# Two graph layers on one core: all scores of a pair in one step, hops within one turn, a loop of two turns

## The chip, the cores and the metric

The kernel runs on one core of one Trainium2 chip. The metric is the device time of one execution in microseconds, the lower the better. The core has a TensorE (PE; its weight loads are shown apart as PEld), a VectorE (DVE), a ScalarE (ACT), a GpSimd (POOL) and a SyncE (SP), which issues the DMAs. Each engine works through its own list of instructions in order and waits at semaphores for the others.

## The reference, cut to what matters

The input is 128 graphs of 128 nodes with 256 features, and an adjacency matrix for each. Two layers follow each other, A and B.

```python
# layer A (8 heads of width 32)
q, k, v = x @ Wq.T + bq, x @ Wk.T + bk, x @ Wv.T + bv
scores  = where(adj == 0, -16384, q_h @ k_h.T)          # per graph and head, 128 x 128
pros    = softmax(scores)
z = v_h
for _ in range(4):                                       # four hops
    z = 0.9 * pros @ z + 0.1 * v_h
x = layernorm(x + z) * gamma + beta
# layer B
nx  = layernorm(x); q, k, v = nx @ wq + bq, ...
att = softmax(q_h @ k_h.T / sqrt(32) + bias(adj)) @ v_h  # bias: 0.1 or minus infinity
x1  = x + att @ wo + bo
out = x1 + gelu(layernorm(x1) @ w1 + b1) @ w2 + b2       # 256 -> 1024 -> 256
```

## The kernel before, in words

Two graphs make a pair; there are 64 pairs. All that is done for a pair is cut into named steps, and the text `ORDER` lists every step once with a lag: `qA/0` is the projection to queries in layer A, for the pair that entered in this turn; `z0/1` is the first hop, for the pair that entered one turn earlier. Lags go up to 3, so a turn works on four pairs at once. `run` walks the list 67 times: 4 turns of the head are written out, turns 4 to 63 are a hardware loop (`Fori`) whose body is one turn, and 3 turns of the tail are written out, the steps of pairs that don't exist being left out. Each engine takes from the list, in its order, what it has to do. The order is thus written out by hand, and each engine's queue is that order.

The steps, with TensorE's part of them:

- `qA kA vA qB kB vB o u0`..`u3`: products of a 256x256 block, each number split into a high and a low part, so 12 matmuls of 128x256 a step (`by_parts`, L328, from `project`, `values`, `output`, `up`). `d0 d1`: 24 such matmuls each (`down`, L444).
- `sA0 sA1 sB0 sB1`: the scores of one graph, 8 heads (`scores`, L365 to L376). Head h sits in 32 rows of the array, and four heads run beside each other. The profile shows a step as 16 matmuls. The result lies in `score_ps`, four banks of 512 columns, of which one graph fills columns 0 to 255. A step waits until the DVE has read the scores of the step before it (`SCORE_ORDER`).
- `mA00` and so on: the DVE adds the mask to four heads' scores and takes their maxima (`maxima`, L579 to L590); `e..`: ACT's exponentials (`exps`, L476); `r..`: the DVE's reciprocals of the sums; `w..`: POOL multiplies (`normalise`, L731).
- `pA00` and so on: 4 transposes of probabilities (`turn_probs`, L382), emptied by ACT (half 0) or the DVE (half 1) into `probsT`.
- `z0`..`z3`: a hop (`hop`, `mix`, L390), shown as 32 matmuls with 32 columns of the array each; ACT copies the result into `zT` (L493). `h0`..`h3`: 4 transposes of `zT` (`turn_back`, L410), from which the DVE makes `z` for the next hop (L613). `pv`: the product with the values in layer B, of the form of a hop.
- `tB tC`: 4 transposes before layer B's projections and before the MLP (L338).
- SP: `lt` loads x turned, `lx` loads x, `laA laB` load the adjacency, `st` stores a pair. POOL: `xs` splits x into parts, `xv` forms x + 0.1 v, `msA msB` masks, `i.` the roots of the layer norms, `g b1 b2` row products and sums.

All PE results but the scores go through a ring of four PSUM banks (`ring_ps`): a step takes the next bank and waits until the step four earlier has been emptied (`take`).

The loop's closing branch has line L237 in the profile:

```python
def run(eng, steps):
    for i in range(DEPTH + 1):
        steps(Body(i, G))
    with eng.Fori(DEPTH + 1, G) as i:
        steps(Body(i))
    for i in range(G, G + DEPTH):
        steps(Body(i, G))
```

Of the kernel before, what the change touches and what calls it, by code (L numbers as in the profile page):

```python
# [13 lines left out]
P = 128  # L14
H = 256
# [37 lines left out]
for _l in "AB":  # L53
    for _n in "qk":
        KINDS[f"{_n}{_l}"] = ("project", _n, _l)
    KINDS[f"v{_l}"] = ("values", _l)
    KINDS[f"la{_l}"] = ("load_adj", _l)
    KINDS[f"ms{_l}"] = ("masks", _l)
    for _b in range(GB):
        KINDS[f"s{_l}{_b}"] = ("scores", _l, _b)  # L60
# [27 lines left out]
class Body:  # L88


    def __init__(self, i, pairs=None):
        self.i, self.pairs = i, pairs
        self.names = [n for n in NAMES if self.runs(n)]
        self.counts = {}
# [13 lines left out]
    def second(self, name):  # L108

        return self.pairs is None or self.pair(name) > 0  # L110
# [14 lines left out]
def build(nc, x, xT, adj, WqT, bq, WkT, bk, WvT, bv, gamma, beta, ln1_g, ln1_b, ln2_g, ln2_b,  # L125
          wq, lbq, wk, lbk, wv, lbv, wo, bo, w1, b1, w2, b2, out):
    G = x.shape[0] // GB
    assert x.shape[1:] == (P, H) and x.shape[0] % GB == 0 and G > DEPTH + 2
# [6 lines left out]
    with ExitStack() as ctx:  # L135
# [46 lines left out]
        probsT = {l: sb(f"probsT_{l}", [P, GB, NH, P]) for l in "AB"}  # L182
        zT = sb("zT", [P, GB, C, P])
# [14 lines left out]
        w1_raw = probsT["A"][:, :, :, :].rearrange("p b h n -> p (b h n)").rearrange("p (c n) -> p c n", c=C)  # L198
        w2_raw = probsT["B"][:, :, :, :].rearrange("p b h n -> p (b h n)").rearrange("p (c n) -> p c n", c=FC)
# [54 lines left out]
        def _(sp):  # L254
# [12 lines left out]
            def steps(body):  # L267
                def load_turned(name):
                    if body.second(name):
# [3 lines left out]
                def load_adj(name, l):  # L273
                    if body.second(name):
# [3 lines left out]
                def load_x(name):  # L278
                    if body.second(name):
# [16 lines left out]
        def _(pe):  # L296
# [14 lines left out]
            def steps(body):  # L311
# [53 lines left out]
                def scores(name, l, b):  # L365
# [28 lines left out]
                def hop(name, k):  # L394
# [7 lines left out]
                    mix(name, z if k else v["A"], probsT["A"])  # L402

                def turn_back(name, k):
                    emptied(name, f"z{k}")
                    take(name)
                    for b in range(GB):
                        for c in range(C):
                            at = (b * C + c) * P
                            mm = pe.transpose(ring(name)[:, at:at + P], zT[:, b, c, :], ident[:, :])  # L410
                    mm.then_inc(s_full[name], 1)

                def attend(name):
# [4 lines left out]
                    mix(name, v["B"], probsT["B"])  # L418
# [35 lines left out]
        def _(act):  # L454
# [3 lines left out]
            def steps(body):  # L458
# [26 lines left out]
                def turn_probs(name, l, b, half):  # L485
                    if half == 0:
                        full(name)
                        act.activation(probsT[l][:, b, 0:HR, :], ring(name).rearrange("p (h n) -> p h n", h=HR),
                                       ACT.Copy).then_inc(s_out[name], 1)

                def hop(name, k):
                    full(name)
                    act.activation(zT[:, :, :, :], ring(name).rearrange("p (b c n) -> p b c n", b=GB, c=C),  # L493
# [23 lines left out]
        def _(dve):  # L517
# [31 lines left out]
            def steps(body):  # L549
# [9 lines left out]
                def edge_bias(name):  # L559
                    dve.wait_ge(s_adj["B"], 16 * (body.pair(name) + 1))  # L560
                    if body.second(name):
# [9 lines left out]
                def values(name, l):  # L571
                    if l == "A" and body.second(name):
# [3 lines left out]
                    dve.tensor_tensor(v[l][:, :, :], ring(name).rearrange("p (b n) -> p b n", b=GB),  # L576
                                      row[:, :].unsqueeze(1).to_broadcast([P, GB, H]), ALU.add).then_inc(s_out[name], 1)

                def maxima(name, l, b, half):  # L579
                    u = UNIT[l, b]  # L580
                    if half == 0:
                        dve.wait_ge(s_full[f"s{l}{b}"], body.count(name))
                        dve.wait_ge(s_mask[l], body.count(name))
                        wait_apart()
                    for r in range(HR):
                        h = half * HR + r
                        t = dve.tensor_tensor_reduce(probs[:, u, h, :], score_ps[:, r, half * P:(half + 1) * P],  # L587
# [15 lines left out]
                def turn_probs(name, l, b, half):  # L603
                    if half == 1:
                        full(name)
                        dve.tensor_copy(probsT[l][:, b, HR:NH, :], ring(name).rearrange("p (h n) -> p h n", h=HR))\
                           .then_inc(s_out[name], 1)

                def turn_back(name, k):
                    full(name)  # L610
                    ps = ring(name).rearrange("p (b n) -> p b n", b=GB)
                    if k < HOPS - 1:
                        dve.scalar_tensor_tensor(out=z[:, :, :], in0=v["A"][:, :, :], scalar=ALPHA / KEEP ** (k + 1), in1=ps,  # L613
                                                 op0=ALU.mult, op1=ALU.add).then_inc(s_out[name], 1)
                    else:
                        if body.second(name):
                            dve.wait_ge(s_x1, body.count(name, 1))
                        dve.wait_ge(s_xv, body.count(name))
                        dve.scalar_tensor_tensor(out=y[:, :, :], in0=ps, scalar=KEEP ** HOPS, in1=xv[:, :, :],
# [7 lines left out]
                def output(name):  # L627
                    full(name)
                    dve.wait_ge(s_x1b, body.count(name))
                    if body.second(name):  # L630
# [45 lines left out]
        def _(pool):  # L676
# [10 lines left out]
            def steps(body):  # L687
# [7 lines left out]
                def masks(name, l):  # L695
                    pool.wait_ge(s_adj[l], 16 * (body.pair(name) + 1))
                    if body.second(name):
# [12 lines left out]
                def split_x(name):  # L710
                    pool.wait_ge(s_xT, 16 * (body.pair(name) + 1))
                    if body.second(name):
# [8 lines left out]
                def shares(name):  # L721
                    if body.second(name):
                        pool.wait_ge(s_out["h3"], body.count(name, 1))
# [77 lines left out]
```

## Time and profile before

| | us |
|---|---|
| median of 3 runs | 2408.23 |
| lowest, highest | 2403.92, 2408.38 |
| the profiled execution's own time | 2406.89 |
| its span | 2405.3 |

| engine | busy us | share of the span |
|---|---|---|
| PE | 2318.2 | 96% |
| PE weight loads | 2165.6 | 90% |
| ACT | 1917.6 | 80% |
| DVE | 1738.8 | 72% |
| POOL | 1571.8 | 65% |

A busy PE counts the time in which any matmul is under way, and matmuls overlap: the next one starts before the last has ended. So how long a step holds the PE is read from the start of its first matmul to the start of the next step's first, and that is what the chain of waits lists as a step's time.

### The profile page before, as it was taken

What the parts mean: (1) busy time and instruction counts of PE and PEld (TensorE: products, weight loads), DVE (VectorE), ACT (ScalarE), POOL (GpSimd) and SP (SyncE); (2) the same over time, 40 slices, a digit from 0 to 9 for tenths busy, and PEclk for the clock granted to TensorE, in tenths of its full rate; (3) what the DMA queues carried; (4) which work ended last, traced back from release to release, by engine and by line L of the source; (5) the groups of instructions that cost most, each with busy time, mean ns of one, the idle gap of its engine ahead of it and who ended that gap; (6) DMA issues with size and microseconds to landing.
All of it is one profiled execution on the core that took longest, in us unless ns stands there. A gap on an engine that the chain in (4) does not pass through costs nothing.

```text
span 2405.3 us, 81001 instructions
## 1 busy us (share of the span) xinstructions
PE 2318.2 (96%) x29492; PEld 2165.6 (90%) x29492; DVE 1738.8 (72%) x7457; ACT 1917.6 (80%) x6462; POOL 1571.8 (65%) x1610
## 2 busy tenths in 40 slices
PE   2789999999999999999999999999999999999997
PEld 2689999999999999999999999999999999999987
DVE  2577777777777777777777777777777777777774
ACT  0578888888888888888888888888888888888884
POOL 0566766666666666666766666676676666666662
PEclk9899999999999999999999999999999999999999
DMA  3010110110110010011011011011011011011000
GB/s 98 15 32 21 35 33 20 35 33 21 34 33 24 30 33 30 24 33 35 20 33 35 20 33 35 20 33 35 20 35 33 20 35 33 22 32 33 25 22 14
DMA packets 95390, 72.27 MB, mean 30 GB/s; under 512 B 9600, under 2 KB 95104, under 8 KB 95360
## 3 DMA queue, kind: packets, MB, share of 16 engines
q1 hardware_dynamic: 95360, 71.87, 9.9%
q8 instruction: 19, 0.31, 0.1%
q14 instruction: 11, 0.09, 0.0%
HBM read 55.06 MB, written 16.78 MB: 30 GB/s over the span
## 4 chain that ended last, share of the span: by engine, by line
PE 92%; ACT 3%; DVE 2%; issue 1%; POOL 1%; DMA 0%; ACTq 0%; SPq 0%; DVEq 0%; POOLq 0%
PE ring_ps L328 42%; PE ring_ps L444 14%; PE ring_ps L390 13%; PE ring_ps L382 10%; PE ring_ps L410 5%; PE score_ps L373 5%; PE ring_ps L338 2%; ACT zT L493 2%; ACT probs L480 0%; DVE stats L642 0%; DVE probs L587 0%; POOL rstd L745 0%; DVE w_low L545 0%; POOL x L752 0%; POOL x L754 0%
## 5 line engine op out<-in xcount | busy, mean ns | idle before, releaser
L480 ACT ACTIVATE probs<-probs,negmax 128x128 f32<-128x128 f32 x2048 | 793.2, 391 | 71.4 <-DVE negmax L587 70.7
L736 POOL TENSOR_TENSOR probs<-probs,rinv 128x512 f32<-128x512 f32 x512 | 556.5, 1108 | 270.7 <-DVE rinv L601 270.7
L480 ACT ACTIVATION_READ_ACCUMULATOR probs<-probs,negmax 128x1 f32 x2048 | 389.2, 190 | 0.0
L587 DVE CUSTOM_DVE_ANT_0 probs<-score_ps,mask_B 128x128 f32<-128x128 f32 x1024 | 230.3, 286 | 126.2 <-issue 126.2
L328 PE MATMUL ring_ps<-inT_C_high,w_high 128*128 128x256 f32 x1024 | 308.9, 302 | 1.7 <-DVE inT_C_low L568 1.7
L328 PE MATMUL ring_ps<-inT_C_high,w_low 128*128 128x256 f32 x1024 | 287.3, 281 | 0.0
L328 PE MATMUL ring_ps<-inT_C_low,w_high 128*128 128x256 f32 x1024 | 287.2, 280 | 0.0
L382 PE MATMUL ring_ps<-ident,probs 128*128 128x128 f32 x2048 | 283.4, 277 | 3.4 <-ACT hT_high L507 1.5
L444 PE MATMUL ring_ps<-w_high,hT_high 128*128 128x256 f32 x1024 | 284.1, 277 | 0.3 <-DVE hT_low L660 0.3
L444 PE MATMUL ring_ps<-w_high,hT_low 128*128 128x256 f32 x1024 | 283.6, 277 | 0.0
L444 PE MATMUL ring_ps<-w_low,hT_high 128*128 128x256 f32 x1024 | 283.5, 277 | 0.0
L660 DVE TENSOR_TENSOR hT_low<-hidden,hT_high 128x512 fp32r<-128x512 f32 x256 | 204.2, 798 | 90.4 <-ACT hT_high L507 90.4
L507 ACT ACTIVATE hidden<-ring_ps,b_col 128x256 f32<-128x256 f32 x512 | 217.5, 482 | 42.1 <-PE ring_ps L328 41.4
L382 PEld LDWEIGHTS ring_ps<-ident,probs 128*128 128x128 f32 x2048 | 227.6, 142 | 17.9 <-issue 14.4
L613 DVE SCALAR_TENSOR_TENSOR z<-v_A,ring_ps 128x512 f32<-128x512 f32 x192 | 131.0, 682 | 140.5 <-PE ring_ps L410 140.5
L587 DVE CUSTOM_DVE_ANT_0 probs<-score_ps,mask_A 128x128 f32<-128x128 f32 x1024 | 225.8, 283 | 3.7 <-issue 1.5
L507 ACT ACTIVATE hT_high<-ring_ps,b_col 128x256 fp32r<-128x256 f32 x512 | 218.6, 493 | 0.0
L742 POOL TENSOR_TENSOR rstd<-moments,eps 128x2 f32<-128x2 f32 x192 | 59.7, 311 | 235.5 <-DVE moments L647 235.5
L390 PE MATMUL ring_ps<-probsT_A,z 128*32 128x128 f32 x6144 | 207.5, 276 | 2.2 <-DVE z L613 2.0
L493 ACT ACTIVATE zT<-ring_ps 128x512 f32<-128x512 f32 x256 | 153.5, 600 | 63.4 <-PE ring_ps L390 63.3
L328 PEld LDWEIGHTS ring_ps<-inT_C_high,w_high 128*128 128x128 f32 x1024 | 194.1, 190 | 2.1 <-DVE inT_C_low L568 2.1
L328 PEld LDWEIGHTS ring_ps<-inT_C_low,w_high 128*128 128x128 f32 x1024 | 195.6, 191 | 0.0
(149 smaller groups left out, 7350.4 us busy)
## 6 DMA issues: line engine op xcount, KB each, us to landing
xT_sb<-in_xT_dram SPq DMA_DIRECT2D x64, 256.0 KB, 2.8
x_sb<-in_x_dram SPq DMA_DIRECT2D x64, 256.0 KB, 3.3
out_dram<-x SPq DMA_DIRECT2D x128, 128.0 KB, 1.7
adj_A<-in_adj_dram SPq DMA_DIRECT2D x64, 128.0 KB, 2.6
adj_B<-in_adj_dram SPq DMA_DIRECT2D x64, 128.0 KB, 2.1
probsT_A<-in_L_gnn_w_dram SPq DMA_DIRECT2D x1, 1024.0 KB, 7.9
probsT_B<-in_L_gnn_w_dram SPq DMA_DIRECT2D x1, 1024.0 KB, 10.0
probs<-in_L_gnn_Wq_dram SPq DMA_DIRECT2D x1, 256.0 KB, 2.7
```

The lines of the kernel that those rows point to most:

```text
L328: mm = pe.matmul(dst, left(a, kc), right(b, kc), start=(n == 0), stop=(n == len(pairs) - 1))
L373: mm = pe.matmul(score_ps[:, r, c * P:(c + 1) * P], qT[l][r * HD:(r + 1) * HD, c, b * P:(b + 1) * P], kT[l][r * HD:(r + 1) * HD, c, b * P: ...
L382: mm = pe.transpose(ring(name)[:, r * P:(r + 1) * P], probs[:, UNIT[l, b], half * HR + r, :], ident[:, :])
L390: mm = pe.matmul(ring(name)[r * HD:(r + 1) * HD, (b * C + c) * P:(b * C + c + 1) * P], src[:, b, h * HD:(h + 1) * HD], prT[:, b, h, :], st ...
L444: mm = pe.matmul(ring(name)[:, 0:H], hT[a][:, f, b * P:(b + 1) * P], w2_p[c][:, f, :], start=(n == 0), stop=(n == len(pairs) - 1))
L480: e = act.activation(probs[:, u, h, :], probs[:, u, h, :], ACT.Exp, bias=negmax[:, u, h:h + 1], scale=-1.0, accum_out=sums[:, u, h:h + 1])
L493: act.activation(zT[:, :, :, :], ring(name).rearrange("p (b c n) -> p b c n", b=GB, c=C), ACT.Copy).then_inc(s_out[name], 1)
L507: e = act.activation(dst[:, i, :], ring(name)[:, i * T:(i + 1) * T], ACT.Gelu, bias=b1_col[:, 2 * f + i:2 * f + i + 1])
L587: t = dve.tensor_tensor_reduce(probs[:, u, h, :], score_ps[:, r, half * P:(half + 1) * P], mask[l][:, b, :], -1.0, HIGHEST, ALU.add, ALU.m ...
L613: dve.scalar_tensor_tensor(out=z[:, :, :], in0=v["A"][:, :, :], scalar=ALPHA / KEEP ** (k + 1), in1=ps, op0=ALU.mult, op1=ALU.add).then_in ...
L660: dve.tensor_tensor(hT[1][:, 2 * f:2 * f + 2, :], hidden[:, f % 2, :, :], hT[0][:, 2 * f:2 * f + 2, :], ALU.subtract).then_inc(s_h_low[nam ...
L736: pool.tensor_tensor(probs[:, u, hs, :], probs[:, u, hs, :], rinv[:, u, hs].unsqueeze(2).to_broadcast([P, HR, P]), ALU.mult).then_inc(s_pr ...
```

## The change

- `sA0 sA1` become `sA`, and `sB0 sB1` become `sB`: one step computes both graphs of the pair, and graph b lies in columns 256 b to 256 b + 255 of the four banks. `sA` waits for the last maxima of `sB`, and the other way round. The DVE waits once a layer, before the first of the four `maxima` steps.
- `z` and `zT` get a buffer for each hop; `v_A`, `xv` and layer A's `probsT` get two, taken by turns (`side`).
- The hardware loop's body is two turns instead of one: 30 passes instead of 60. The head stays 4 turns, the tail 3.
- `ORDER` is another one. Lags change for `tB` (1 to 2), `eA11 pA00 pA01 eb laB` (0 to 1), `g i1` (2 to 1), `i2` (3 to 2), `lx wA0 wA1` (1 to 0).

TensorE's steps before: o kB pA10 pA11 qB z0 sB0 h0 qA z1 kA h1 tC sB1 z2 vB h2 u0 sA0 z3 pB00 u1 pB01 h3 u2 pB10 pB11 u3 sA1 pv vA d0 d1 tB pA00 pA01. After: tB pA00 o pA01 pA10 qB pA11 kB z0 sB h0 qA z1 vB h1 tC kA z2 u0 h2 sA z3 u1 pB00 h3 u2 u3 pB10 vA pB11 pB01 d0 pv d1.

```diff
 ORDER = """
-g/2 o/3 kB/2 pA10/1 pA11/1 qB/2 z0/1 eB00/2 lt/0 y2/3 sB0/2 i1/2 mB00/2 h0/1 mB01/2 n2/3 qA/0 z1/1 eB01/2 kA/0 h1/1
-mB10/2 mB11/2 wA0/1 tC/3 sB1/2 rB0/2 z2/1 vB/2 wA1/1 eB10/2 eB11/2 h2/1 xs/0 rB1/2 mA00/0 laA/0 u0/3 sA0/0 lx/1 mA01/0
-b1/2 laB/0 i2/3 z3/1 msA/0 pB00/2 u1/3 c0/3 pB01/2 h3/1 u2/3 b2/3 y0/1 xv/1 pB10/2 c1/3 wB0/2 pB11/2 u3/3 eA00/0 sA1/0
-n0/1 msB/1 c2/3 wB1/2 c3/3 mA10/0 i0/1 mA11/0 y1/1 st/3 pv/2 rA0/0 eA01/0 n1/1 vA/0 eA10/0 d0/3 eA11/0 d1/3 rA1/0 tB/1
-pA00/0 pA01/0 eb/0
+eA11/1 tB/2 pA00/1 o/3 pA01/1 lt/0 pA10/1 qB/2 y2/3 xs/0 pA11/1 kB/2 z0/1 xv/1 sB/2 eB00/2 msA/0 b1/2 eb/1 n2/3 mB00/2
+wB0/2 h0/1 mB01/2 qA/0 z1/1 laB/1 mB10/2 eB10/2 mB11/2 vB/2 laA/0 msB/1 wB1/2 h1/1 lx/0 tC/3 rB0/2 eB01/2 kA/0 st/3
+z2/1 eB11/2 u0/3 h2/1 sA/0 rB1/2 z3/1 mA00/0 u1/3 i0/1 c0/3 b2/3 g/1 pB00/2 mA01/0 i1/1 wA0/0 wA1/0 h3/1 y0/1 u2/3
+c1/3 c2/3 u3/3 n0/1 pB10/2 c3/3 mA10/0 vA/0 pB11/2 eA00/0 pB01/2 y1/1 mA11/0 d0/3 rA0/0 eA01/0 i2/2 n1/1 eA10/0 pv/2
+d1/3 rA1/0
 """
...
+    def side(self, name):
+
+        return (self.odd + LAG[name]) % 2
...
-        v = {l: sb(f"v_{l}", [P, GB, H]) for l in "AB"}
-        xv = sb("xv", [P, GB, H])
-        z = sb("z", [P, GB, H])
+        v_A = [sb(f"v_A{i}", [P, GB, H]) for i in range(2)]
+        v_B = sb("v_B", [P, GB, H])
+        xv = [sb(f"xv{i}", [P, GB, H]) for i in range(2)]
+        z = [sb(f"z{k}", [P, GB, H]) for k in range(HOPS - 1)]
...
-        probsT = {l: sb(f"probsT_{l}", [P, GB, NH, P]) for l in "AB"}
-        zT = sb("zT", [P, GB, C, P])
+        probsT_A = [sb(f"probsT_A{i}", [P, GB, NH, P]) for i in range(2)]
+        probsT_B = sb("probsT_B", [P, GB, NH, P])
+        zT = [sb(f"zT{k}", [P, GB, C, P]) for k in range(HOPS)]
...
         def run(eng, steps):
-            for i in range(DEPTH + 1):
+            head = DEPTH + 1 + (G - DEPTH - 1) % 2
+            for i in range(head):
                 steps(Body(i, G))
-            with eng.Fori(DEPTH + 1, G) as i:
-                steps(Body(i))
+            with eng.Fori(head, G - 1, 2) as i:
+                steps(Body(i, odd=head % 2))
+                steps(Body(i + 1, odd=(head + 1) % 2))
...
-                def scores(name, l, b):
+                def scores(name, l):
                     emptied(name, "q" + l)
                     emptied(name, "k" + l)
                     old, back = body.before(SCORE_ORDER, name, 1)
                     if old:
-                        pe.wait_ge(s_masked[f"m{old[1:]}1"], body.count(old, back))
-                    for h in range(NH):
-                        r, c = h % HR, h // HR
-                        mm = pe.matmul(score_ps[:, r, c * P:(c + 1) * P],
-                                       qT[l][r * HD:(r + 1) * HD, c, b * P:(b + 1) * P],
-                                       kT[l][r * HD:(r + 1) * HD, c, b * P:(b + 1) * P], start=True, stop=True)
+                        pe.wait_ge(s_masked[f"m{old[1:]}{GB - 1}1"], body.count(old, back))
+                    for b in range(GB):
+                        for h in range(NH):
+                            r, c = h % HR, h // HR
+                            mm = pe.matmul(score_ps[:, r, (b * C + c) * P:(b * C + c + 1) * P],
+                                           qT[l][r * HD:(r + 1) * HD, c, b * P:(b + 1) * P],
+                                           kT[l][r * HD:(r + 1) * HD, c, b * P:(b + 1) * P], start=True, stop=True)
                     mm.then_inc(s_full[name], 1)
...
                 def maxima(name, l, b, half):
                     u = UNIT[l, b]
-                    if half == 0:
-                        dve.wait_ge(s_full[f"s{l}{b}"], body.count(name))
+                    if b == 0 and half == 0:
+                        dve.wait_ge(s_full["s" + l], body.count(name))
                         dve.wait_ge(s_mask[l], body.count(name))
                         wait_apart()
...
                 def shares(name):
-                    if body.second(name):
-                        pool.wait_ge(s_out["h3"], body.count(name, 1))
+                    sum_ = xv[body.side(name)]
+                    if body.later(name, 2):
+                        pool.wait_ge(s_out["h3"], body.count(name, 2))
```

## Rows read from the trace of the kernel before

**Rows 1.** The page, part 1: busy time, share of the span, instructions.

```profile
PE 2318.2 (96%) x29492; PEld 2165.6 (90%) x29492; DVE 1738.8 (72%) x7457; ACT 1917.6 (80%) x6462; POOL 1571.8 (65%) x1610
```

**Rows 2.** Busy time by window: head, loop, tail; length, then PE, PEld, DVE, ACT, POOL.

```profile
60.00:215.00 155.00, 130.45 (x1652) 118.35 (x1653) 99.92 (x448) 104.00 (x369) 93.92 (x99) 0.91 0.09 25
260.00:2290.00 2030.00, 2026.53 (x26085) 1897.47 (x26084) 1522.78 (x6573) 1699.69 (x5722) 1395.35 (x1420) 1.00 0.10 29
2290.00:2405.00 115.00, 99.25 (x1091) 91.97 (x1089) 65.03 (x255) 73.45 (x233) 48.19 (x50) 0.96 0.04 14
```

**Rows 3.** The chain that ended last, 994 to 1031 us: start, us, engine, line.

```profile
999.93 1.05 PE ring_ps L390 x32
1000.98 0.02 issue
1001.00 0.61 ACT zT L493
1001.61 0.04 issue
1001.65 0.66 PE ring_ps L410 x4
1002.31 1.38 PE ring_ps L328 x12
1003.68 1.01 PE ring_ps L390 x32
1004.70 1.61 PE ring_ps L328 x12
1006.31 0.44 PE ring_ps L410 x4
...
1007.18 0.66 PE score_ps L373 x16
1007.84 1.01 PE ring_ps L390 x32
...
1013.98 0.58 PE ring_ps L382 x4
```

**Rows 4.** Waits of the PE's weight loads, 994.2 to 1351.5 us: total us, times, longest.

```profile
PEld ring_ps L410 <- ACT zT L493: 2.5, 10, 0.3
```

**Rows 5.** DMA queues: head (60 to 215 us), then loop (260 to 2300 us).

```profile
q8 instruction: 13, 0.21, 0.6%
...
q1 hardware_dynamic: 78432, 59.79, 9.8%
issues: line engine op xcount, KB each, median us to landing
```

**Rows 6.** PE's sequencer, 994.2 to 1351.5 us (ten turns), lines L316, L370, L323, L237.

```profile
L316 PEldq EVENT_SEMAPHORE  x259: 51/51/51, 995.7 to 1351.3; - x130
L370 PEldq EVENT_SEMAPHORE  x40: 51/51/51, 1000.1 to 1340.3; - x40
L323 PEldq EVENT_SEMAPHORE  x40: 51/51/51, 997.9 to 1342.6; - x40
L237 PEldq COMPARE_BRANCH  x10: 207/208/208, 994.1 to 1316.0; - x10
```

**Rows 7.** DMA issues: KB each, median us from issue to landing.

```profile
out_dram<-x SPq DMA_DIRECT2D x128, 128.0 KB, 1.7
h_col<-in_L_gnn_ln_b_dram SPq DMA_DIRECT2D x2, 1.0 KB, 2.2
xT_sb<-in_xT_dram SPq DMA_DIRECT2D x64, 256.0 KB, 2.8
```

**Rows 8.** DVE and POOL, 1000 to 1360 us: two groups, then a wait.

```profile
L613 DVE SCALAR_TENSOR_TENSOR z<-v_A,ring_ps 128x512 f32<-128x512 f32 x30 | 20.5, 682 | 20.9 <-PE ring_ps L410 20.9
L718 POOL TENSOR_TENSOR inT_A_low<-xT_sb,inT_A_high 128x512 fp32r<-128x512 f32 x11 | 14.2, 1287 | 0.9
POOL inT_A_high L716 <- DMA xT_sb<-in_xT_dram: 16.4, 10, 1.8
```

More of the change, by code:

```diff
@@ L56 @@
     KINDS[f"v{_l}"] = ("values", _l)
+    KINDS[f"s{_l}"] = ("scores", _l)
     KINDS[f"la{_l}"] = ("load_adj", _l)
@@ L106, in count, with later @@
         return self.counts[n]
-    def second(self, name):
-        return self.pairs is None or self.pair(name) > 0
+    def later(self, name, n=1):
+        return self.pairs is None or self.pair(name) >= n
+    def side(self, name):
+        return (self.odd + LAG[name]) % 2
     def before(self, order, name, apart):
@@ L268, in load_turned @@
                 def load_turned(name):
-                    if body.second(name):
+                    if body.later(name):
                         sp.wait_ge(s_split, body.count(name, 1))
@@ L273, in load_adj @@
                 def load_adj(name, l):
-                    if body.second(name):
+                    if body.later(name):
                         sp.wait_ge(s_mask[l], body.count(name, 1))
@@ L278, in load_x @@
                 def load_x(name):
-                    if body.second(name):
+                    if body.later(name):
                         sp.wait_ge(s_xv, body.count(name, 1))
@@ L401, in hop @@
                                 emptied(name, f"pA{b}{half}")
-                    mix(name, z if k else v["A"], probsT["A"])
+                    mix(name, z[k - 1] if k else v_A[body.side(name)], probsT_A[body.side(name)])
                 def turn_back(name, k):
@@ L487, in turn_probs @@
                         full(name)
-                        act.activation(probsT[l][:, b, 0:HR, :], ring(name).rearrange("p (h n) -> p h n", h=HR),
+                        dst = probsT_A[body.side(name)] if l == "A" else probsT_B
+                        act.activation(dst[:, b, 0:HR, :], ring(name).rearrange("p (h n) -> p h n", h=HR),
                                        ACT.Copy).then_inc(s_out[name], 1)
@@ L560, in edge_bias @@
                     dve.wait_ge(s_adj["B"], 16 * (body.pair(name) + 1))
-                    if body.second(name):
+                    if body.later(name):
                         dve.wait_ge(s_mask["B"], body.count(name, 1))
@@ L571, in values @@
                 def values(name, l):
-                    if l == "A" and body.second(name):
+                    if l == "A" and body.later(name):
                         dve.wait_ge(s_xv, body.count(name, 1))
@@ L575, in values @@
                     row = bvA_row if l == "A" else bvB_row
-                    dve.tensor_tensor(v[l][:, :, :], ring(name).rearrange("p (b n) -> p b n", b=GB),
+                    dst = v_A[body.side(name)] if l == "A" else v_B
+                    dve.tensor_tensor(dst[:, :, :], ring(name).rearrange("p (b n) -> p b n", b=GB),
                                       row[:, :].unsqueeze(1).to_broadcast([P, GB, H]), ALU.add).then_inc(s_out[name], 1)
@@ L605, in turn_probs @@
                         full(name)
-                        dve.tensor_copy(probsT[l][:, b, HR:NH, :], ring(name).rearrange("p (h n) -> p h n", h=HR))\
+                        dst = probsT_A[body.side(name)] if l == "A" else probsT_B
+                        dve.tensor_copy(dst[:, b, HR:NH, :], ring(name).rearrange("p (h n) -> p h n", h=HR))\
                            .then_inc(s_out[name], 1)
@@ L629, in output @@
                     dve.wait_ge(s_x1b, body.count(name))
-                    if body.second(name):
+                    if body.later(name):
                         dve.wait_ge(s_stored, 16 * GB * body.pair(name))
@@ L696, in masks @@
                     pool.wait_ge(s_adj[l], 16 * (body.pair(name) + 1))
-                    if body.second(name):
+                    if body.later(name):
                         for b in range(GB):
@@ L711, in split_x @@
                     pool.wait_ge(s_xT, 16 * (body.pair(name) + 1))
-                    if body.second(name):
+                    if body.later(name):
                         for n in ("qA", "kA", "vA"):
@@ L748, in scale_shift @@
                 def scale_shift(name):
-                    if body.second(name):
+                    if body.later(name):
                         pool.wait_ge(s_nx, body.count(name, 1))
@@ L756, in plus_bo @@
                 def plus_bo(name):
-                    if body.second(name):
+                    if body.later(name):
                         pool.wait_ge(s_out["o"], body.count(name, 1))
```

31 lines of the change are left out of this document (15 added, 16 removed).

## The prediction

> **What bounds the kernel now.** I read the page's busy shares first: PE 96%, its weight loads 90%, ACT 80%, DVE 72%, POOL 65% [rows 1]. Then the same by window. In the loop PE is busy 2026.5 of 2030 us, ACT 84%, DVE 75%, POOL 69% [rows 2]; so the idle time is in the head and the tail (the windows leave 24.6 and 15.8 us there), and the loop, 60 of the 67 turns, is PE's. One turn is 35.8 us: a pair has 460 matmuls (29,492 less the 52 of the start, over 64 [rows 1]), so the window's 26,085 are 56.7 turns in 2030 us [rows 2]. Third, since a busy PE hides short gaps, I took the chain of waits for one turn [rows 3]. The reader is to see there that nearly every piece is PE's own, and what a step holds PE for: 12 wide matmuls 1.38 to 1.42 us, but 1.61 behind a hop or scores; 4 transposes 0.44, but 0.58 behind one; a hop 1.01; a score step of one graph 0.66. Only one piece of a turn isn't PE: ACT's copy between `z0` and `h0`.
>
> **The change on PE.** (a) Scores. Four steps of 0.66 = 2.64 us a turn go. Each of the two new ones adds 16 matmuls to such a step. Rows have no such step. Below: a hop has 16 matmuls more than a score step and takes 0.35 us more. Above: 0.66, nothing saved. I take 0.44, what 4 passes of 128 columns cost in the transposes [rows 3], since 16 score matmuls run four beside each other and so make 4 passes. New: 2 x 1.10 = 2.20, a saving of 0.44 us a turn (0 to 0.62).
>
> (b) Leaving the narrow forms. Before, five steps stand behind a hop or scores: `h0`, `pB00` (+0.14 each by 0.58 against 0.44), `kA`, `vB`, `vA` (+0.20 each by 1.61 against 1.41), 0.88 in all. After: `h0` (+0.14), `vB`, `u0`, `u1`, `d1` (+0.20 each), 0.94. That is 0.06 us a turn more.
>
> (c) The stall at `h0`. Before: from `z0`'s start at 999.93 to `h0`'s at 1001.65 are 1.72 us, where PE's own work is 1.01 + 0.66 = 1.67; and `h0` holds 0.66 instead of 0.58: 0.13 us a turn. The weight loads' waits show 0.25 us a turn there [rows 4]; the part above 0.13 is the ordinary step from form to form. After, `sB` between them takes 1.10, so ACT's 0.61 is covered with 0.3 us to spare. Late next is nothing on PE.
>
> (d) The hops. `z0`-`h0` has `sB` between, `h0`-`z1` `qA`, `z1`-`h1` `vB`, `h1`-`z2` `tC kA`, `z2`-`h2` `u0`, `z3`-`h3` `u1 pB00`: 1.1 us or more for ACT's 0.6 or DVE's 0.68 [rows 8]. The thin one is `h2`-`z3`, now with `sA` alone: 0.44 + 1.10 = 1.54 us from `h2`'s start against about 0.33 (last transpose's start) + 0.27 (its length) + 0.1 + 0.68 = 1.38. It holds if the DVE is free then, and it is: `rB0` before it waits for exponentials that ACT has done two steps earlier. If not, each 0.1 us costs 6 us over the run.
>
> (e) The other moves. Buffers by turns and the lags add no instruction; ACT has the same 30 us of work a turn, its exponentials still in one stretch and its gelus in another. The DVE loses one wait a layer. The one long queue is SP's: `st` waits for `d1`, and `lt laB laA lx` stand behind it. `d1` is now PE's last step of a turn. Behind it come the DVE's emptying and SP's issues of two stores (under 2 us together, an estimate), the turned x lands 2.8 us after its issue [rows 7], and POOL's split is two operations of at most 1.3 each [rows 8]: 7.4 us, while `qA` comes 9.1 us behind `d1` by the steps above. POOL waits at `xs`, now near the top of its list (it waits 1.6 us a turn already [rows 8]), and has 11 us of a turn free. So nothing here. If that cover goes, POOL's `w` steps are late and PE with them.
>
> So PE's turn is 0.44 - 0.06 + 0.13 = 0.51 us shorter. Bounds: 0.07 (no saving in (a)) to 0.69. For 64 pairs 33 us (4 to 44). Head and tail have the same number of turns; their gaps, 40 us, I leave.
>
> **The loop's body.** This is the part that decides. The head shows that straight code is fetched as it goes: 13 fetches on the instruction queue of 0.21 MB in 155 us [rows 5], that is 16.2 KB each, and 1652 + 1653 PE instructions plus some 144 of its sequencer in that time, so one fetch for about 265 instructions of PE (at 64 bytes or so each). In the loop there is none in 2040 us: the queue isn't in the list at all. So a turn's code stays: 459 + 459 records, 34 semaphore waits [rows 2, 6] and some 6 register and branch instructions, 960 instructions, 3.6 blocks, touching 4 or 5, and the one that is fetched ahead. The closing branch costs 0.21 us of a sequencer that is ahead of the array, so nothing.
>
> After, the body is two turns: 2 x 956 (two score steps fewer) = 1,912 instructions or 7.2 blocks, touching 8 or 9, and the next one ahead: 9 or 10 blocks. The rows show 6 that stay and nothing larger. Two ways, then. If all stay: 0. If the first block has been given up when the branch goes back, PE stands until it is there again, 30 times. Price: a fetch's own packet, 0.6% of 16 x 155 us over 13 = 1.14 us [rows 5], and the time from issue to landing of small transfers, 1.7 to 2.2 us [rows 7]; from below 1.14, from above 3.3. I take 1.14 + 1.7 = 2.8, less the 0.2 us by which the sequencer is ahead of the array (branch at 994.1 to 994.3, the next step's loads at 994.6) = 2.6 us. Nothing hides it, since the loop is PE's. 30 x 2.6 = 78 us (28 to 93). I take the second way: the store is finite, a fetch ahead must overwrite something, and what is oldest is the block that the branch needs. ACT's and DVE's bodies (about 100 and 120 busy instructions a turn [rows 2]) are short and I expect nothing there.
>
> [...]
>
> Sum: span 2405.3 - 33 + 78 = 2450. The profiled execution took 2406.9, 1.6 more than its span, and the median of the runs is 2408.2, 2.9 more than that span: 2453 us.
>
> **Rivals.** *Everything stays.* For it: no fetch at all in the loop before, and the new body is 122 KB, which might still be held. Against: only half of it is shown to fit. Time: 2408.2 - 33 = 2375 us, faster (2358 to 2402 by the bounds of (a) and by the eleven steps of 12 wide matmuls, which take 1.38 or 1.42 for no reason that the chain shows: up to 0.2 us a turn either way). This is the rival on the other side. It decides from one thing, whether the first block outlives the branch. *A cheap refetch.* The block is missing, but only its packet of 1.14 us less 0.2 is waited for: 30 x 0.94 = 28 us, 2403 us. For it: queues are idle. Against: no transfer here lands in under 1.7 us. *Resident, but a hop is late.* `z3` waits for a DVE that is in a 0.6 us operation: 0.45 us a turn, 29 us: 2404 us, no change. Against: the DVE is free 25% of the loop, and before `h2` above all.
>
> **Chances.** Forecast (a refetch at 2 us or more) 0.50; everything stays 0.36; cheap refetch 0.06; a late hop 0.05; others 0.03. A measurement of this kernel tells 0.2% from no change. Faster 0.40: the resident case and a part of the cheap one. Same 0.04. Slower 0.56: the forecast, and parts of the small cases. The range is 2360 to 2478; the forecast's own is 2425 to 2478.
>
> **What would show it.** Fetches on the instruction queue inside the loop, one or more in each 70 us, and a gap of 2 to 3 us in PE between `d1` and `tB` in every second turn, none in the others: right. No fetch in the loop: wrong, and 2375. Score steps of x32 at 1.10 us in the chain, no ACT piece before `h0`: (a) and (c). A PE wait on `z` of hop 2 ahead of `z3`: (d) wrong. Inside a pass, two turns should take 2 x 35.3 us plus the gap.

## The result, and the profile after

| | us |
|---|---|
| after, median of 4 runs | 2566.36 (2564.83 to 2568.24) |
| before, beside it on the same chip | 2408.31 (2403.92 to 2408.83) |
| ratio, 95% interval | 1.0661 (1.0642 to 1.0679) |
| span of the profiled execution | 2566.4 |

The change makes the kernel 6.6% slower, 158 us. The forecast was 2453 us, slower by 45; the result lies 88 us above the upper end of the range. The refetch at the loop's branch is there, and so is the cheaper score step. What the forecast had at nothing, the order of the DVE's list, costs 66 us where two of its steps stand, beside 84 for the loop.

The page of after: busy shares and the instruction queue (busy us, share of the span, number; queue: packets, MB, share of 16 engines). They answer to [rows 1, 5].

```profile
PE 2342.0 (91%) x29492; PEld 2189.6 (85%) x29492; DVE 1873.2 (73%) x7329; ACT 1931.0 (75%) x6462; POOL 1554.8 (61%) x1610
q8 instruction: 313, 5.13, 0.9%
```

The instruction queue alone, within the loop (260 to 2300 us), where the kernel before had none:

```profile
q8 instruction: 265, 4.34, 0.9%
```

265 fetches in 2040 us, in 26.5 passes of 76.9 us: ten a pass. The waits of PE, in all (engine, what waited, for whom: total us, times, the longest):

```profile
PE ring_ps L400 <- DVE probsT_B L619: 76.3, 62, 3.2
PE ring_ps L347 <- issue: 58.1, 29, 2.3
```

The first is `pv`, in nearly every turn, the second `tB` behind the branch, once a pass. So two costs, of different kinds, and neither is on PE's own work. The chain of waits from one branch on, with the DVE's part that ends at the next `pv` (start us, length us, what; answers to [rows 3]):

```profile
1009.93 1.08 PE ring_ps L400 x32
1011.01 3.02 PE ring_ps L454 x24
1014.04 1.81 issue
1015.85 0.65 PE ring_ps L347 x4
...
1022.40 1.01 PE ring_ps L400 x32
1023.42 1.14 PE score_ps L383 x32
1024.56 0.59 PE ring_ps L420 x4
...
1037.08 0.74 ACT hT_high L518 x2
...
1037.85 0.08 DVE hT_low L673
1037.92 1.26 issue
...
1040.10 0.61 DVE y L632
...
1045.25 0.60 DVE hT_low L673
1045.85 0.20 DVE probs L599
...
1046.69 0.60 DVE v_A L588
1047.30 1.20 DVE probsT_B L619 x2
1048.50 0.35 issue
1048.85 1.08 PE ring_ps L400 x32
1049.93 3.03 PE ring_ps L454 x24
1052.96 0.44 PE ring_ps L347 x4
```

The reader is to see three things. `d1` (L454) at 1011.01 is followed by 1.81 us in which nothing is waited for that the profile shows, then `tB`; one turn later (1052.96) `tB` follows at once: the gap is the branch's. Behind `z0` (L400) stands `sB` (L383) and then `h0` (L420), with no piece of ACT between them. And the chain, PE's alone before, goes through ACT and a long run of the DVE, whose last work is the two copies of `probsT_B` for `pv`.

The chain behind the next branch:

```profile
1089.89 1.95 issue
1091.84 0.65 PE ring_ps L347 x4
1092.48 0.44 PE ring_ps L392 x4
1092.92 2.18 PE ring_ps L337 x12
1095.11 1.71 PE ring_ps L392 x8
1096.81 1.42 PE ring_ps L337 x12
```

`o` takes 2.18 us where it took 1.37 one pass earlier, and 8 transposes 1.71 instead of 0.88. The windows of the two stretches (window, length, each engine's busy time, granted clock, DMA share, GB/s) say why:

```profile
1014.00:1024.00 10.00, 8.19 (x109) 7.83 (x112) 6.35 (x14) 3.88 (x8) 5.09 (x7) 1.00 0.26 70
1090.00:1101.00 11.00, 9.16 (x88) 8.84 (x89) 5.73 (x14) 3.37 (x7) 5.13 (x7) 0.84 0.22 63
```

The granted clock fell to its lower level, 0.50 of full speed (1094 to 1096 us), for some 3.5 us right behind the gap (0.84 over 11 us); in the kernel before the loop has it at 1.00 throughout [rows 2].

### The profile page after: what moved, and what is told of

It is laid out like the page before. It is cut to its first block, busy times and chain, and to the rows that moved or that the text cites. A ratio compares the mean times of both kernels' runs of the same rounds, so it can differ in the third digit from the quotient of the medians.

```text
span 2566.4 us, 80016 instructions
## 1 busy us (share of the span) xinstructions
PE 2342.0 (91%) x29492; PEld 2189.6 (85%) x29492; DVE 1873.2 (73%) x7329; ACT 1931.0 (75%) x6462; POOL 1554.8 (61%) x1610
## 3 DMA queue, kind: packets, MB, share of 16 engines
q8 instruction: 313, 5.13, 0.9%
## 4 chain that ended last, share of the span: by engine, by line
PE 43%; ACT 22%; DVE 19%; issue 10%; POOL 4%; DMA 0%; DVEq 0%; ACTq 0%; POOLq 0%
PE ring_ps L337 17%; ACT probs L490 9%; PE ring_ps L454 8%; PE ring_ps L400 7%; PE ring_ps L392 5%; DVE probs L599 4%; ACT L518 3%; DVE probsT_B L619 3%; POOL rstd L759 3%; PE ring_ps L347 2%; PE score_ps L383 2%; DVE y L667 2%; ACT hidden L518 2%; PE ring_ps L420 2%; ACT hT_high L518 2%
## 5 line engine op out<-in xcount | busy, mean ns | idle before, releaser
L750 POOL TENSOR_TENSOR probs<-probs,rinv 128x512 f32<-128x512 f32 x512 | 529.2, 1054 | 359.6 <-DVE rinv L613 359.6
L392 PE MATMUL ring_ps<-ident,probs 128*128 128x128 f32 x2048 | 312.3, 282 | 14.0 <-POOL probs L750 5.3
L454 PE MATMUL ring_ps<-w_high,hT_high 128*128 128x256 f32 x1024 | 300.0, 293 | 0.3 <-DVE hT_low L673 0.3
L454 PE MATMUL ring_ps<-w_high,hT_low 128*128 128x256 f32 x1024 | 285.8, 279 | 0.0
L454 PE MATMUL ring_ps<-w_low,hT_high 128*128 128x256 f32 x1024 | 285.8, 279 | 0.0
L673 DVE TENSOR_TENSOR hT_low<-hidden,hT_high 128x512 fp32r<-128x512 f32 x256 | 214.3, 857 | 93.6 <-ACT hT_high L518 93.6
L392 PEld LDWEIGHTS ring_ps<-ident,probs 128*128 128x128 f32 x2048 | 240.9, 146 | 29.5 <-issue 22.6
L599 DVE CUSTOM_DVE_ANT_0 probs<-score_ps,mask_A 128x128 f32<-128x128 f32 x1024 | 232.2, 281 | 8.9 <-issue 0.5
L400 PE MATMUL ring_ps<-probsT_A,z 128*32 128x128 f32 x6144 | 207.5, 276 | 2.3 <-DVE z L626 2.3
L454 PEld LDWEIGHTS ring_ps<-w_high,hT_high 128*128 128x128 f32 x1024 | 192.0, 187 | 13.5 <-issue 12.5
L337 PEld LDWEIGHTS ring_ps<-inT_C_high,w_low 128*128 128x128 f32 x1024 | 195.1, 190 | 0.0
```

The lines of the kernel that those rows point to most:

```text
L337: mm = pe.matmul(dst, left(a, kc), right(b, kc), start=(n == 0), stop=(n == len(pairs) - 1))
L392: mm = pe.transpose(ring(name)[:, r * P:(r + 1) * P], probs[:, UNIT[l, b], half * HR + r, :], ident[:, :])
L400: mm = pe.matmul(ring(name)[r * HD:(r + 1) * HD, (b * C + c) * P:(b * C + c + 1) * P], src[:, b, h * HD:(h + 1) * HD], prT[:, b, h, :], st ...
L454: mm = pe.matmul(ring(name)[:, 0:H], hT[a][:, f, b * P:(b + 1) * P], w2_p[c][:, f, :], start=(n == 0), stop=(n == len(pairs) - 1))
L673: dve.tensor_tensor(hT[1][:, 2 * f:2 * f + 2, :], hidden[:, f % 2, :, :], hT[0][:, 2 * f:2 * f + 2, :], ALU.subtract).then_inc(s_h_low[nam ...
L750: pool.tensor_tensor(probs[:, u, hs, :], probs[:, u, hs, :], rinv[:, u, hs].unsqueeze(2).to_broadcast([P, HR, P]), ALU.mult).then_inc(s_pr ...
```

## The experiments

Theory: two causes that add. (L) The body of two turns doesn't stay in PE's instruction store, and each of 30 branches costs a gap and, often, a stretch at the lower clock. (Q) In the new order the DVE's list has maxima ahead of the copies that `pv` needs. Rivals: the whole is the loop; the whole is the order; or the merged score step itself is at fault, as its maxima come later and in one lot. Lengths of steps, and of turns, are read below from the start of a step's first matmul to the start of the next step's; a gap is read from the start of a step's last matmul to the start of the next step's first. They are medians over 46 turns of the loop. An ordinary gap is not 0: it is 0.12 us behind a wide step, 0.20 around a hop or scores, 0.11 from one step of transposes to the next and 0.03 from transposes to a wide step.

**e1, the loop of two turns alone.** The kernel before, with its own order:

```diff
-            with eng.Fori(DEPTH + 1, G) as i:
+            with eng.Fori(DEPTH + 1, G - 1, 2) as i:
                 steps(Body(i))
+                steps(Body(i + 1))
```

> The kernel before with nothing changed but the loop: its body is two turns. Theory R (the first block of a body of some 1,920 PE instructions has been given up when the branch goes back): 30 gaps of about 2.8 us in PE at the closing branch, 240 to 270 fetches in the loop, 2408 + 84 = about 2492 us. Rival S (the extra time came with the new order of steps, the fetches are hidden): 2408 us, fetches or not.

Measured: 2549.86 us, ratio 1.059 (1.0561 to 1.062). Nothing else changed, so the loop's body alone costs 142 us here. PE's wait and, from the chain, the branch's gap:

```profile
PE ring_ps L329 <- issue: 97.4, 29, 3.9
```
```profile
1008.67 3.26 issue
1011.93 5.48 PE ring_ps L329 x24
```

The gap is 3.57 us where 0.10 stood, 30 times: 104 us. The rest is the clock, which stood at its lower level, 0.50, for 89 us of the loop, so it can cost 44 us at most: `o` and `kB` behind the gap take 5.48 us in the chain, and by their medians 2.22 and 1.82 us instead of 1.50 and 1.38.

**e2, the merged scores alone.** The kernel before with `sA` and `sB` at the places of `sA0` and `sB0`:

```diff
-y2/3 sB0/2 i1/2 ... tC/3 sB1/2 rB0/2 ... u0/3 sA0/0 lx/1 ... eA00/0 sA1/0
+y2/3 sB/2 i1/2 ... tC/3 rB0/2 ... u0/3 sA/0 lx/1 ... eA00/0
```

> The kernel before with the merged scores alone: sA stands where sA0 stood, sB where sB0 stood, one turn in the loop. By the score steps measured after (1.10 us for x32 against 2 x 0.66) and no stall at h0: 0.22 x 2 + 0.1 us a turn, 34 us less, about 2375 us. Rival: the first maxima come later and the DVE's queue pushes that onto PE: 2400 us or more.

Measured: 2434.18 us, ratio 1.0107 (1.0089 to 1.0125): the rival's time, but not its queue. The score step is as cheap as forecast (1.10 in the chain), but `sB1` had been the cover between `h1` and `z2`. The DVE takes up z 0.03 us behind the last transpose, so it isn't late; PE has too little to do meanwhile:

```profile
1018.98 0.45 PE ring_ps L411 x4
...
1019.46 0.70 DVE z L614
...
1020.20 1.08 PE ring_ps L391 x32
```

A step that is removed had been hiding something; without other steps moved, merging loses. Further waits stand ahead of `pv` (a gap of 0.33 us where 0.20 is ordinary) and ahead of `pA00`, behind `tB` (0.31 where 0.11 is).

**e3, the new order in a loop of one turn.** After, with one buffer where two went by turns:

```diff
-            with eng.Fori(head, G - 1, 2) as i:
-                steps(Body(i, odd=head % 2))
-                steps(Body(i + 1, odd=(head + 1) % 2))
+            with eng.Fori(DEPTH + 1, G) as i:
+                steps(Body(i, odd=0))
```

> The changed kernel with a loop of one turn: in its order all hops of a pair lie in one turn, so single buffers for v_A, xv and layer A's probsT do, and the body is one turn. Theory R+Q (the refetch and a late DVE are two costs that add): the gaps at the branch go, 84 us, the waits of pv for the DVE (about 1.3 us a turn) and the slower 24-matmul steps stay: about 2480 us. Rival T (the queues run late only because each pass starts with a stall): all goes, about 2375 us.

Measured: 2482.04 us, ratio 1.0309 (1.029 to 1.0327), as expected. After less e3 is 84 us: the price of the loop. The instruction queue of the whole run, and PE's wait for the DVE:

```profile
q8 instruction: 19, 0.31, 0.0%
PE ring_ps L398 <- DVE probsT_B L617: 76.7, 62, 3.2
```

The fetches are those of head and tail, as before; the wait at `pv` is that of after, unchanged. So cause Q doesn't hang on the loop. With all else that is new in the order, it is 74 us of the 158.

**e4, the fetch hinted.** After, the loop opened with `hint_back_edge=True`. The trace then has a BRANCH_PREFETCH_HINT at the top of each pass, 30 on PE's sequencer (L246):

```diff
-            with eng.Fori(head, G - 1, 2) as i:
+            with nc.Fori(head, G - 1, 2, engines=OrderedEngineSet([eng.engine]), hint_back_edge=True) as i:
```

> The changed kernel with a prefetch hint for the closing branch at the top of each pass. Theory R: the fetches stay (8 or 9 a pass) but the branch finds its target, so it is the one-turn kernel's time, about 2480 us, if fetching itself costs nothing; if the fetches slow PE between branches (the steps of 24 matmuls take 2.82 us to their last start instead of 2.61), up to 27 us more, about 2507 us. Rival: the hint does nothing for a body that fills the store, 2566 us.

Measured: 2491.93 us, ratio 1.0347 (1.0329 to 1.0366).

```profile
q8 instruction: 285, 4.67, 0.8%
```

285 fetches against 313: the body is still fetched in every pass, but the gap between `d1` and `tB` is 0.38 us instead of 2.25, and the loop's clock is at 1.00. Nearly one fetch a pass is gone, the one that in after begins about 1 us into the branch. The branch itself takes 1.93 us in its median (3.91 in after), and `d1`'s last matmul starts 1.88 us behind its start. So the cost is the wait for the first block after the branch, and not the fetching: e4 is 10 us above e3, and about 8 of them are what is left of the gap (30 x 0.27 us).

**e8, the same hint in e1**:

> The kernel before with a loop body of two turns and a prefetch hint for the closing branch. Theory R (the cost of two turns is the wait for the branch's target and the slower clock behind it): fetches stay, gap and low clock go, 2408 to 2415 us. Rival (the fetches themselves slow PE, whatever the branch finds): 2430 us or more.

Measured: 2418.09 us, ratio 1.0061 (1.0045 to 1.0076); of the 142 us of e1 15 are left. The window 1000 to 2000 of e1, and that of e8 (clock third from the end):

```profile
1000.00:2000.00 1000.00, 953.72 (x12024) 892.13 (x12013) 703.86 (x3043) 785.05 (x2648) 643.35 (x655) 0.98 0.10 29
```
```profile
1000.00:2000.00 1000.00, 996.01 (x12834) 928.68 (x12833) 748.97 (x3235) 832.99 (x2804) 684.13 (x696) 1.00 0.11 31
```

**e5 and e6, one and two maxima moved back.** e3 with `mA10` behind `pB01`; then also `mA01` behind `u2`:

```diff
-c3/3 mA10/0 vA/0 pB11/2 eA00/0 pB01/2 y1/1            (e5)
+c3/3 vA/0 pB11/2 eA00/0 pB01/2 mA10/0 y1/1
-pB00/2 mA01/0 i1/1 wA0/0 wA1/0 h3/1 y0/1 u2/3         (e6)
+pB00/2 i1/1 wA0/0 wA1/0 h3/1 y0/1 u2/3 mA01/0
```

> The one-turn kernel of the new order with one DVE step moved: the maxima mA10 behind the emptying of pB01 instead of ahead of vA's. Theory Q (pv waits 1.2 us a turn for a DVE that has maxima queued ahead of the two copies it waits for): the copies come 0.84 us sooner, 64 x 0.84 = 54 us less, 2482 to about 2428 us. Rival (the wait is set by the chain of gelu, low part and norm before it, and the maxima only fill a gap): within 10 us of 2482.

> The same with mA01 moved too, from ahead of h3's sum to behind the first norm's statistics. Theory Q: h3's sum and with it y0, the root and n0 come 0.84 us sooner, and mA01 fills the DVE's wait for POOL's root; the rest of the waits of pv and of pB01's bank goes, another 25 to 45 us: 2383 to 2405 us, 2385 if the 24-matmul steps also go back to 0.113 us a matmul. Rival (c1 and c2, now 0.84 us later behind mA01, hold the gelu of u3 and c3): no better than the run before, about 2428 us.

Measured: 2444.96 us, ratio 1.017 (1.0155 to 1.0186), and 2413.05 us, ratio 1.0035 (1.0021 to 1.0049). The gap between `d0` and `pv` is 1.48 us in e3, 0.63 in e5, 0.21 in e6, and PE's wait for `probsT_B`, 76.7 us in e3, is 24.5 in e5:

```profile
PE ring_ps L398 <- DVE probsT_B L617: 24.5, 62, 2.4
```

One lot of four maxima is 0.84 us, and moving it takes 0.85 us from the wait: two edits of the list, PE's steps untouched, and the ratio falls from 1.0309 to 1.0035: 66 us come back. That is cause Q, shown. e5 fell 17 us short of its 2428, since waits of 0.2 us come up at `tB`. e6 lies 8 us above its range. What is left in it beside ordinary steps is 0.28 us ahead of `pB01` (a gap of 0.39) and 0.12 ahead of `tB`: 35.81 - 0.40 = 35.41 us, 0.1 above the turn that the prediction had (35.3).

e5 is the cleaner of the two: the normalising of y stays at 864 ns in it, as in e3. In e6 other DVE operations change their length too: the normalising of y falls to 409 ns and the low parts of `h` rise from 855 to 1126 (means by group). So that the second lot was worth its own 0.84 us is not shown; what its place in the list costs in all is.

**e7 and e11, the merged scores with cover put back in the old order.** e2 with `vB` ahead of `z2` and `u0` moved; in e7 `h2` stands behind `rB1` in the list, in e11 ahead of it:

```diff
-rB0/2 z2/1 vB/2 wA1/1 eB10/2 eB11/2 h2/1 xs/0 rB1/2 mA00/0 laA/0 u0/3 sA/0          (e2)
+rB0/2 vB/2 z2/1 wA1/1 eB10/2 eB11/2 xs/0 rB1/2 mA00/0 laA/0 u0/3 h2/1 sA/0          (e7)
+rB0/2 vB/2 z2/1 wA1/1 eB10/2 eB11/2 u0/3 h2/1 xs/0 rB1/2 mA00/0 laA/0 sA/0          (e11)
```

> The kernel before with merged scores, and vB put between tC and z2, u0 between z2 and h2. Theory: the 0.41 us a turn that z2 waited for the DVE in the run with merged scores alone goes, 26 us: 2434 to 2408 us; what is left against 2375 are the slower 24-matmul steps (2.71 us to the last start against 2.61) and pA00's wait behind tB. Rival: the DVE is late in this order wherever z2 stands: 2430 us.

> The kernel before with the merged scores (as in e2) and with vB ahead of z2 and u0 ahead of h2, so that every hop has work between; h2 now stands ahead of rB1 in the DVE's list (in e7 it stood behind it, and z3 waited 2.6 us for a DVE that itself waited for exponentials). Theory (each loss of e2 and e7 is a place in a queue, and the score step itself is worth 0.44 us a turn less): the waits ahead of z2 (0.41 us) and z3 go, what is left of e2 are 0.2 us ahead of tB and 0.1 us ahead of pv, so 36.20 - 0.41 = 35.8 us a turn, 2434 - 26 = 2408 us or a little below. Rival (merging delays the maxima of a pair as a whole and the DVE is then late somewhere else): a wait of 0.5 us or more at another step, and 2430 us or more.

Measured: 2644.0 us, ratio 1.0995 (1.098 to 1.101), and 2554.1 us, ratio 1.062 (1.0603 to 1.0638). Both missed by far. In e7 the DVE stands at `rB1` for ACT's exponentials while the z of `h2` is behind it, and PE has a gap of 2.6 us ahead of `z3`, 2.4 more than is ordinary. Behind it the clock is often at its lower level (109 us of the loop), so `u1` takes 2.32 us instead of 1.47 in its median:

```profile
PE ring_ps L391 <- DVE z L614: 152.4, 66, 3.7
```

In e11 that wait is gone and another has come, 1.9 us ahead of `u1`; and in both `u0`, now nearer to `tC`, waits 0.3 us for the DVE's low part of its operand. `u0` stands now four ring steps before `u1`, so `u1` takes its bank, and ACT empties `u0` only behind 8 exponentials (16 instructions) and the load of its table (1.28 us). The chain of e11:

```profile
1028.05 3.07 ACT probs L481 x16
...
1031.13 1.28 ACT L508
...
1032.43 0.84 ACT hidden L508 x2
1033.27 0.74 ACT hT_high L508 x2
1034.00 0.04 issue
1034.05 1.66 PE ring_ps L328 x12
```

e11's rival was right that a wait would come elsewhere, and had the engine wrong: not the DVE's maxima, but ACT's queue through the ring.

**e9, the second lot of maxima behind `c1`.** In e6 `u3`'s bank was late, for ACT's second half of `h` waits for `c1`, which the DVE did behind `mA01`:

```diff
-y0/1 u2/3 mA01/0
-c1/3 c2/3
+y0/1 u2/3
+c1/3 mA01/0 c2/3
```

> The kernel of e6 with one more step moved: the maxima mA01 stand behind c1 (the low part of the second half of h) in DVE's list instead of ahead of it. In e6 the wide step for d waited for nothing any more, but pB01 still started 0.39 us behind pB11 instead of 0.03: its bank of the ring is u3's, which ACT empties only when c1 is there. Theory (the DVE's queue is what sets these waits): c1 comes some 0.9 us earlier, u3 is emptied in time, 0.36 us a turn go, 64 x 0.36 = 23 us: 2413 - 23 = 2390 us, faster than the kernel before (2405 to 2408). Rival (the bank is late for ACT's own queue, in which u3's gelus stand behind u2's whatever the DVE does): the gap stays 0.39 us and the time 2413.

Measured: 2406.32 us, ratio 1.0003 (0.9994 to 1.0013): as the kernel before, not 2390. The wait ahead of `pB01` is gone as the theory said (a gap of 0.11 us where e6 has 0.39). But 0.11 and not 0.03 is the ordinary gap behind another transpose, so 0.28 us a turn were to be had, with 0.04 in `pB01` itself, and not 0.36. The waits ahead of `pv` and `tB` grow by 0.09 and 0.11 us, and 0.12 us a turn are left (35.81 to 35.69). By their means the normalising of y takes 879 ns again, and the low parts of `h` 859; that this makes the two waits grow is likely, and was not tried.

**e10, `y1` and `n1` earlier in the DVE's list.**

```diff
-pB01/2 mA10/0 y1/1 mA11/0 d0/3 rA0/0 eA01/0 i2/2 n1/1
+pB01/2 y1/1 mA10/0 mA11/0 d0/3 n1/1 rA0/0 eA01/0 i2/2
```

> e9 with two more steps of the DVE's list moved: y1 ahead of mA10, and n1 ahead of rA0. In e6 a wait of 0.12 us stood between d1 and tB (0.23 us against 0.12), for n1 (the normalised rows that tB turns) stands behind rA0, which waits for ACT's exponentials. Theory: that gap goes back to 0.12 us, 64 x 0.12 = 8 us less than e9: about 2382 us. Rival (POOL's two operations for the root of the variance set n1's time, not the DVE's queue): as e9, or slower if mA10, now later, makes the exponentials late for rA0 and wA0: then a wait comes ahead of pA00 and the time is above e9.

Measured: 2457.57 us, ratio 1.0219 (1.0202 to 1.0236). The rival's second half: ACT waits for the DVE's maxima 182.3 us in all (104.3 in e9), the late reciprocals hold POOL's products, and `pA00` waits for them in every turn. Which of the two moves did it was not tried apart.

```profile
PE ring_ps L390 <- POOL probs L748: 40.4, 64, 4.2
```

**e12, `o` ahead of `tB`, and `n1` behind `pv`.**

```diff
-eA11/1 tB/2 pA00/1 o/3 pA01/1 ... i2/2 n1/1 eA10/0 pv/2
+eA11/1 o/3 tB/2 pA00/1 pA01/1 ... i2/2 eA10/0 pv/2 n1/1
```

> e9 with the output projection o ahead of tB on PE, and n1 behind the emptying of pv in the DVE's list. In e9 PE still stands 0.23 us a turn between d1 and tB, which turns the rows that n1 normalised; n1's chain (y1 behind POOL's x1, POOL's root, the DVE) ends 0.4 us too late and moving it ahead in the list alone made other work late (e10). Theory (the wait is the latency of that chain, and a step that is ready covers it): o needs only pv's result, which lies ready at d1's end, so o starts behind d1 without a wait, tB comes 1.4 us later and finds its rows; one change of form fewer as well (d1 and o are both wide). 0.23 to 0.35 us a turn less than e9's 35.69: 2406 - 64 x 0.29 = 2387 us, faster than the kernel before by 0.6 to 0.9%. Rival (o's low part of its operand, behind ACT's copy and then the DVE, is late too, or tB so near qB that qB waits): a wait of the same size at o or qB, and 2400 us or more.

Measured: 2511.23 us, ratio 1.0402 (1.0384 to 1.0419). `o` and `tB` follow without a wait, as meant. But the emptying of `o` writes the buffer that `st` is still reading, so it waits for the store's landing, and `pA10`, which takes its bank, starts 1.6 us late. The chain of e12:

```profile
1031.65 0.42 DVE x L678
...
1032.22 1.73 DMA out_dram<-x
...
1033.97 0.70 DVE x L643
...
1034.81 0.63 PE ring_ps L390 x4
```

No kernel of the twelve beats the one before. The best, e9, is level with it.

## Why the prediction was right and wrong

After less before is 158 us. By the ratios to the kernel before, times 2408: 84 for the loop (1.0661 less e3's 1.0309), 66 for the two lots of maxima (e3 less e6's 1.0035) and 8 for all the rest, in which the forecast gain of 33 is used up. In e6's turn the scores and the stall give 0.55 us and the other steps some 0.25; `d0 d1` take 0.4 and waits another 0.4. So its loop is level with that of before, and most of the 8 us lie in the head and the tail.

- **(a) and (c), the scores and the stall: right.** The score steps and the stall at `h0` took 0.787 + 3 x 0.657 = 2.76 us before and take 2 x 1.104 = 2.21: 0.55 us a turn, forecast 0.57. No piece of ACT stands ahead of `h0`. Score matmuls run four beside each other: at 1007.11 in the kernel before four start within 20 ns, and the last three lots of four 0.11 us apart. What (c) ends with, "Late next is nothing on PE", is wrong: `pv` is late, see (e).
- **(b), the change of forms: right in part.** For the steps other than `d0 d1` it had 0.14 us less, and e6 and e9 show some 0.25 less. `d0` and `d1` hold 2.81 us from their first to their last matmul, 2.61 before: 0.4 us a turn, of which (b) had 0.20 for `d1`. The step behind transposes adds 0.1 for `d0`, and 24 matmuls come 117.7 ns apart instead of 113.3 (in e3 this holds for `d0` alone, and `d1` has 113.4). In e2, with `d0` and `d1` in their old places, they also take 2.71. Why there are two pitches no run shows. The prediction knew of them (1.38 or 1.42) and had them in the bounds for its eleven steps of 12 wide matmuls, and only there; for the pitch of `d0 d1` it had nothing.
- **(d), the hops: right.** No wait stands between `h2` and `z3` in after. The same rule, applied to e2's gap between `h1` and `z2` (0.41 us of wait), and broken in e7, gives the size of what it guards.
- **(e), the other moves: wrong, and this is the failed step.** The prediction followed SP's queue through the new order and wrote "So nothing here". The DVE's it costed only as free time (75% busy). But a list has places, not shares: ahead of the copies for `pv` stand now two lots of maxima (0.84 us each), which had been elsewhere, and `pv` waits 1.27 us a turn. Moving them back brought 66 us, and the wait of 0.28 us ahead of `pB01` that e9 took away was the same list's. In SP's queue it was right, by little: the emptying and the two stores that it put at under 2 us end 1.5 us behind `d1`'s last matmul in the kernel before (993.46 to 994.97); e9's DVE waits 45.2 us for stores in all, and e12 shows what stands behind that.
- **The loop: right in mechanism, and nearly in size.** Forecast 30 x 2.6 = 78 us; measured 84, made of a shorter gap (2.25 - 0.12 = 2.13 us, 64 in all) and the rest, mostly a clock that the prediction had not thought of: it stood at its lower level, 0.50, for 51 us of the loop, which costs 26 at most. Some 6 us of the rest are `d1`'s slower pitch in after (60 x 0.1 us), which e3 doesn't have. The rivals *everything stays*, *a cheap refetch* and *a late hop* fall: 265 fetches in the loop, 2.1 us each pass, no wait at `z3`. The gap is 3.5 us in e1, whose body is as long, though the branch itself takes 3.8 us there and 3.9 here (medians). The last matmul ahead of the gap starts 0.4 us into the branch there and 1.9 us into it here, which is the difference.

PE holds a body of 960 instructions (19 fetches in e3, all outside the loop) and not one of 1,912 (313). A fetch brings 16.4 KB (5.13 MB over 313). In the head of the kernel before 12 of them, those from 64.9 to 199.4 us, go with some 3,000 instructions of PE and its sequencer: one for about 250, at 65 bytes or so each, where the forecast had 265. The code is fetched ahead: no 16.4 KB fetch begins between 199.4 us and 2324.1, the loop's first pass closes at 206.5, and from the last branch (2317.8) on PE works for 6.3 us without one, busy in 6.10 of 6.10 us with 69 matmuls. Ten fetches a pass in after are the 9 or 10 blocks of the forecast, so all of its code is fetched anew in each pass, as it is when the oldest goes first. How much is held between 960 and 1,912 instructions no run shows. The stall lies in the closing branch itself, 0.21 us of PE's sequencer in the kernel before, 3.91 in after.

The range was too narrow on the slow side because nearly all its width came from the branch; and even by its own terms, 4 us of gain and 93 for the branch, it would have ended at 2497 us and not at 2478. A change that rewrites the lists of four engines has a cost in each, and the one rival for it (a late hop, 0.05) stood for all of them.

## What to carry to other kernels

When steps are reordered, write out for each consumer on the bound engine which engine feeds it last, and add up what stands ahead of that producer in its own list, in the old order and in the new: an engine with a quarter of its time free still delivers 1.3 us late. A step that is removed or made shorter was somebody's cover; look for what it hid before you count the gain (e2), and look at the ring's distance too, not only at the step before (e11). Don't double a loop's body on an engine that then no longer holds it, or hint the backward branch: 142 us became 15 (e8), and 84 became 10 (e4).

## What the runs showed of the hardware

- A gap of 2 to 3.5 us in PE can bring the granted clock to its lower level for a few microseconds behind it: in e1, with gaps of 3.5 us, to 0.50 for 89 us of the loop in all, in e7, with 2.6 us in each turn, for 109 us, and in after, with 2.2, for 51 us, behind about half of its gaps. In e11, with 1.9 us in each turn, it was once, for 3.4 us, and in e12, with 1.7, never; nor in the loops of before, e2 to e6 and e8 to e10, whose gaps are shorter (summed from the granted clock of the records).
- The DVE can stand inside an operation while POOL works. After's first low part of `h` takes 1.41 us where the next in the same turn take 0.66 to 0.69. The timeline of DVE and of POOL (start us, length us, what):

```profile
1037.85 1.41 DVE L673 TENSOR_TENSOR hT_low<-hidden,hT_high 128x512 fp32r<-128x512 f32 x1 [1.29 <-ACT hT_high L518]
```
```profile
1036.67 2.04 POOL L750 TENSOR_TENSOR probs<-probs,rinv 128x512 f32<-128x512 f32 x2
```

POOL ends at 1038.71, and the DVE 0.55 us later, near the length that the operation has alone. By groups, the normalising of y rose with the new neighbours from 410 ns (before, L654) to 864 (after, here), which is 0.9 us a turn, and that of the rows for `tC` (tile n) from 409 to 1114 ns, which is 1.4. In all the DVE is busy 1873.2 us instead of 1738.8, 2.1 us a turn more, with fewer instructions:

```profile
L667 DVE TENSOR_SCALAR y<-y,moments,rstd 128x256 f32<-128x256 f32 x128 | 105.6, 864 | 39.7 <-POOL rstd L759 39.7
```

The two normalisings of y in a turn are not alike: the one at 1043.57 takes 1.36 us, beside POOL's `x<-x,b_row` (1043.50 to 1044.77), and the next, with POOL idle, 0.40. Over 53 turns of the loop their means are 1356 and 401 ns. Likewise the low part of `h` takes 1.41 to 1.42 us in each of the 53 turns beside POOL's product of `probs`, and the other three 0.66 to 0.69. Not every pair does it: `pv`'s copies take 671 to 677 ns with POOL at work beside them. What sets the pairs apart no run shows. The normalising stands ahead of those copies too; how much of `pv`'s wait it makes was not tried.
- The hint at the top of a pass leaves the fetches (285 of 313) and takes most of the stall: a gap of 0.38 us in e4 where after has 2.25, and of 0.42 in e8 where e1 has 3.57.
